# A recommender tower: pairs of two sample sets packed into four chunks, tables loaded in four parts, and first-layer pieces between transposes and Gram products

### Which function is being tuned?

```python
e = stack([tbl_f[ids[:, f]] for f in range(32)], axis=1)      # 512 x 32 x 256
dots = einsum('bnd,bmd->bnm', e, e)
h = concatenate([dots[:, iu, ju], dense_ctx], axis=1)          # pairs i < j: 512 x (496 + 16)
h = maximum(h @ W_top1 + b_top1, 0)                            # 512 -> 512
h = maximum(h @ W_top2 + b_top2, 0)                            # 512 -> 256
y = h @ W_top3                                                 # 256 -> 1
```

### What does the change do?

For the second and third set (spreads 2 to 5) the pairs are packed densely. Of each sample's symmetric 32x32 Gram matrix, the left 16 columns are copied by ScalarE, and VectorE then overwrites, by a mask, those entries that lie above the diagonal and within 16 of it with the entries of the right 16 columns. That gives 4 chunks of 128 rows, with reordered weights `w1_packed`; the 16 dense values are a fifth matmul of 16 rows. The copies are per 16 samples-by-chunk group: 16 copies of 32x64 on each of the two engines for a spread, and VectorE's wait for ScalarE's. The two sets' pieces go two to a step (steps 18 to 20 and 26 to 28), the first between the transposes and the Gram product, the second after it. A picked table arrives in four transfers. In steps below 16 the picking comes ahead of the Gram product; ScalarE's and VectorE's copies of dots move behind their part of the picking, and a spread's second half moves to the next step up to spread 5.

```diff
-    PLACE.setdefault(4 * n_ + (5 if n_ < 3 else 4), []).append((n_, 1))
+    PLACE.setdefault(4 * n_ + (5 if n_ < 6 else 4), []).append((n_, 1))
...
-PIECES = {8 * b_ + (10 if b_ == 0 else 9) + n_: (b_, n_) for b_ in range(3) for n_ in range(6)}
+PIECES = {10 + n_: (0, n_) for n_ in range(6)}
+PIECES |= {8 * b_ + 10 + n_ // 2: (b_, n_) for b_ in (1, 2) for n_ in (0, 2, 4)}
+
+PIECES_2 = {8 * b_ + 10 + n_ // 2: (b_, n_) for b_ in (1, 2) for n_ in (1, 3, 5)}
+PACKED_SETS = (1, 2)
+PACKED_SPREADS = range(2, 6)
...
+        def packed_slots(k, t, q, half):
+
+            at = UNIT * SPREADS[k][0] - PACKED_FROM + 4 * SLOTS * t
+            cols = FIELDS // 2 * half + SLOTS_Q * q
+            src = gram_ps[k % 2][FIELDS * t:FIELDS * (t + 1), :, cols:cols + SLOTS_Q]
+            dst = packed[FIELDS * q:FIELDS * (q + 1), :, at:at + 4 * SLOTS]
+            return dst, src.rearrange("i g j -> i j g")
...
-                sp.dma_start(raw[:, f % RAW, :, :], picked_tables[f]).then_inc(raw_here[f % RAW], 16)
+                for s in range(0, ROWS_EACH, 2):
+                    sp.dma_start(raw[:, f % RAW, s:s + 2, :],
+                                 picked_tables[f][:, s:s + 2, :]).then_inc(raw_here[f % RAW], 16)
...
+                if 6 <= n < 6 + SLOTS_Q:
+                    sp.dma_start(w1_packed[:, n - 6, :], w1_packed_in[:, n - 6, :]).then_inc(packed_here, 16)
+                if n == 10:
+                    sp.dma_start(w1_dense[:, :], w1_dense_in).then_inc(packed_here, 16)
...
             def place_dots(k, half):    # ScalarE
...
+                if k in PACKED_SPREADS:
+                    for t in (2 * half, 2 * half + 1):
+                        for q in range(STRIPS):
+                            last = act.activation(*packed_slots(k, t, q, 0), ACT.Copy)
+                        last.then_inc(bases_done, 1)
+                    return
...
             def place_dots(k, half):    # VectorE
...
+                if k in PACKED_SPREADS:
+                    for t in (2 * half, 2 * half + 1):
+                        dve.wait_ge(bases_done, STRIPS * (k - PACKED_SPREADS[0]) + t + 1)
+                        for q in range(STRIPS):
+                            dst, src = packed_slots(k, t, q, 1)
+                            mask = above[FIELDS * q:FIELDS * (q + 1), :].unsqueeze(2)
+                            last = dve.copy_predicated(dst, mask.to_broadcast([FIELDS, SLOTS_Q, 4 * SLOTS]), src)
...
+                if b in PACKED_SETS:
+                    for j in range(SLOTS_Q):
+                        pe.matmul(h1_ps(b, m), w1_packed[:, j, P * m:P * (m + 1)], packed[:, j, columns(b)],
+                                  start=(j == 0), stop=False)
+                    last = pe.matmul(h1_ps(b, m), w1_dense[:, P * m:P * (m + 1)], dense[:, columns(b)],
+                                     start=False, stop=True)
...
             for u in range(UNITS - 1):    # TensorE
                 transposes(u, range(gathered_parts(u)))
-                if u >= 1:
-                    gram(u - 1)
-                if u < PICKED_UNIT:
-                    pick(*divmod(u, CHUNKS))
...
+                if u < PICKED_UNIT:
+                    pick(*divmod(u, CHUNKS))
+                elif u in PIECES:
+                    if u == 18:
+                        pe.wait_ge(packed_here, 16 * (SLOTS_Q + 1))
+                    piece(*PIECES[u])
+                if u >= 1:
+                    gram(u - 1)
+                if u < PICKED_UNIT and u in PIECES:
+                    piece(*PIECES[u])
+                if u in PIECES_2:
+                    piece(*PIECES_2[u])
```

More of the change, by code:

```diff
@@ L45 @@
     PLACE.setdefault(4 * n_ + 4, []).append((n_, 0))
-    PLACE.setdefault(4 * n_ + (5 if n_ < 3 else 4), []).append((n_, 1))
+    PLACE.setdefault(4 * n_ + (5 if n_ < 6 else 4), []).append((n_, 1))
 PLACE[30] = [(7, 0), (7, 1)]
-PIECES = {8 * b_ + (10 if b_ == 0 else 9) + n_: (b_, n_) for b_ in range(3) for n_ in range(6)}
+PIECES = {10 + n_: (0, n_) for n_ in range(6)}
[3 more added lines that the diff above has]
+PACKED_SPREADS = range(2, 6)
+PACKED_FROM = UNIT * 8
+PACKED = UNIT * 16
+SLOTS_Q = FIELDS // 2 // STRIPS
 SINGLE = [(UNITS - 2, 0)]
@@ L66, in spread_of, with plain_until, build_program @@
     return next(k for k, (first, n) in enumerate(SPREADS) if first <= u < first + n)
+def plain_until(k):
+    return sum(1 for n in range(k) if n not in PACKED_SPREADS)
 def spreads_until(u):
     return sum(1 for first, n in SPREADS if first + n <= u)
-def build_program(nc, tables, ids, single_ids, picked_ids, slot_rows, picked_tables, dense_t, w1_in, b1_in, w2_in, b2_in, w3_in, y_out):
+def build_program(nc, tables, ids, single_ids, picked_ids, slot_rows, picked_tables, w1_packed_in,
+                  w1_dense_in, above_in, dense_t, w1_in, b1_in, w2_in, b2_in, w3_in, y_out):
     from contextlib import ExitStack
@@ L110, in build_program @@
         embT = sbuf("embT", [P, HELD, CHUNKS, UNIT, FIELDS])
-        dots = sbuf("dots", [P, JO, SAMPLES])
+        dots = sbuf("dots", [P, JO, SAMPLES - PACKED])
+        packed = sbuf("packed", [P, SLOTS_Q, PACKED])
+        dense = sbuf("dense", [DENSE, PACKED])
+        above = sbuf("above", [P, SLOTS_Q], int32)
+        w1_packed = sbuf("w1_packed", [P, SLOTS_Q, HIDDEN1])
+        w1_dense = sbuf("w1_dense", [DENSE, HIDDEN1])
         ident = sbuf("ident", [P, P])
@@ L133, in build_program @@
         w1_here = sem("w1_here")
+        packed_here = sem("packed_here")
+        above_here = sem("above_here")
+        bases_done = sem("bases_done")
         w2_here = sem("w2_here")
@@ L199, in columns @@
             first, n = BATCHES[b]
-            return slice(UNIT * first, UNIT * (first + n))
+            at = UNIT * first - (PACKED_FROM if b in PACKED_SETS else PACKED if b > 0 else 0)
+            return slice(at, at + UNIT * n)
+        def packed_slots(k, t, q, half):
[4 more added lines that the diff above has]
+            return dst, src.rearrange("i g j -> i j g")
         def spread(copy, k, t, q, *args):
@@ L207, in spread @@
             src = gram_ps[k % 2][FIELDS * t:FIELDS * (t + 1), 0:n_slots, JO * q + skip:JO * (q + 1)]
-            at = UNIT * first + n_slots * t
+            at = UNIT * first - (PACKED if k > 1 else 0) + n_slots * t
             dst = dots[FIELDS * q:FIELDS * (q + 1), skip:JO, at:at + n_slots]
@@ L239, in _ @@
             sp.wait_ge(emb_here[0][1], 16)
-            sp.dma_start(dots[0:FIELDS, 0, :], dense_t).then_inc(dense_here, 16)
+            sp.dma_start(dots[0:FIELDS, 0, 0:PACKED_FROM], dense_t[:, 0:PACKED_FROM]).then_inc(dense_here, 16)
+            sp.dma_start(dots[0:FIELDS, 0, PACKED_FROM:],
+                         dense_t[:, PACKED_FROM + PACKED:]).then_inc(dense_here, 16)
+            sp.dma_start(dense[:, :], dense_t[0:DENSE, PACKED_FROM:PACKED_FROM + PACKED]).then_inc(dense_here, 16)
             load_table(1)
@@ L282, in _ @@
         def _(act):
-            for s, dst, src in ((w3_here, w3, w3_in), (b1_here, b1, b1_in), (b2_here, b2, b2_in)):
+            for s, dst, src in ((above_here, above, above_in), (w3_here, w3, w3_in), (b1_here, b1, b1_in), (b2_here, b2, b2_in)):
                 act.dma_start(dst[:, :], src).then_inc(s, 16)
@@ L294, in split_table @@
             def split_table(f):
-                act.wait_ge(raw_here[f % RAW], 16 * (f // RAW + 1))
+                act.wait_ge(raw_here[f % RAW], 16 * (ROWS_EACH // 2) * (f // RAW + 1))
                 if f >= SPLIT:
@@ L355, in _, with clip_of @@
             split_table(0)
+            def clip_of(b, n):
+                if n < M1:
+                    clip_piece(b, n)
+                elif n == M1:
+                    clip_h2(b)
+                else:
+                    take_y(b)
             for u in range(UNITS - 1):
                 take_embT(u)
-                for k, half in PLACE.get(u, ()):
-                    place_dots(k, half)
                 if u < PICKED_UNIT:
@@ L364, in _ @@
                     take_pick(f, c)
[L365 to L372, removed]
+                elif u in PIECES:
+                    clip_of(*PIECES[u])
+                for k, half in PLACE.get(u, ()):
+                    place_dots(k, half)
+                if u < PICKED_UNIT and u in PIECES:
+                    clip_of(*PIECES[u])
+                if u in PIECES_2:
+                    clip_of(*PIECES_2[u])
                 if u == 29:
@@ L453, in place_dots @@
                 dve.wait_ge(gram_done, first + n)
-                for q in range(STRIPS):
-                    last = spread(dve.tensor_copy, k, 2 + half, q)
+                if k in PACKED_SPREADS:
[5 more added lines that the diff above has]
+                            last = dve.copy_predicated(dst, mask.to_broadcast([FIELDS, SLOTS_Q, 4 * SLOTS]), src)
+                else:
+                    for q in range(STRIPS):
+                        last = spread(dve.tensor_copy, k, 2 + half, q)
                 if half == 1:
@@ L476, in _ @@
```

(38 more changed lines are left out.)

### What did one profiled run look like?

One profiled execution on the slowest core, in us unless ns is written; L12 is line 12 of the kernel. 1 busy time (PEld: TensorE's weight loads), 2 busy tenths in 40 slices (PEclk: granted clock), 3 DMA queues, 4 the chain that ended last, 5 costly groups with the idle time before them and its releaser, 6 DMA issues.

```text
span 168.4 us, 7065 instructions
## 1 busy us (share of the span) xinstructions
PE 138.7 (82%) x2944; PEld 123.2 (73%) x2944; DVE 89.2 (53%) x245; ACT 74.2 (44%) x180; POOL 108.3 (64%) x116
## 2 busy tenths in 40 slices
PE   0042989829988892999999997999977999997995
PEld 0032978729978791999999986999866899476874
DVE  2098567718987594734974028218247138053531
ACT  0062347218662581532853336228335236176441
POOL 3777777777777777777777777777777777200000
PEclk9999999996999999599999999999999999999998
DMA  3956998897969678683433433433433333200000
GB/s 41 279 190 223 372 379 254 289 376 203 350 236 257 240 193 307 144 346 101 121 95 99 123 101 103 122 99 103 120 97 106 117 100 109 82 6 4 4 0 0
DMA packets 9987, 27.34 MB, mean 162 GB/s; under 512 B 2914, under 2 KB 4195, under 8 KB 8932
## 3 DMA queue, kind: packets, MB, share of 16 engines
q0 software_dynamic: 5328, 14.56, 28.2%
q1 hardware_dynamic: 4196, 12.33, 22.0%
q10 hardware_dynamic: 432, 0.00, 0.1%
HBM read 26.88 MB, written 0.00 MB: 160 GB/s over the span
## 4 chain that ended last, share of the span: by engine, by line
PE 53%; POOL 25%; issue 9%; DMA 6%; DVE 3%; ACT 2%; ACTq 0%
POOL emb L276 25%; PE mlp_ps L569 14%; PE gram_ps L530 9%; PE embT_ps L513 8%; PE mlp_ps L544 8%; DMA emb<-in_tables,rows 5%; PE mlp_ps L616 5%; PE embT_ps L616 2%; PE embT_ps L589 2%; DVE dots L210 2%; PE mlp_ps L581 2%; DMA ids_sb<-in_ids 1%; PE embT_ps L603 1%; ACT dots L210 1%; PE mlp_ps L628 1%
## 5 line engine op out<-in xcount | busy, mean ns | idle before, releaser
L276 POOL DMA_INDIRECT emb<-in_tables,rows x111 | 107.8, 971 | 35.4 <-issue 32.3
L513 PE MATMUL embT_ps<-ident,emb 128*128 128x128 f32 x222 | 32.6, 283 | 19.6 <-DMA emb<-in_tables,rows 19.6
L217 DVE COPY embT<-embT_ps 128x512 f32<-128x512 f32 (+1 forms) x32 | 20.0, 624 | 52.3 <-PE embT_ps L513 52.1
L513 PEld LDWEIGHTS embT_ps<-ident,emb 128*128 128x128 f32 x222 | 26.0, 146 | 21.9 <-issue 11.2
L544 PE MATMUL mlp_ps<-onehot,high 128*128 128x256 f32 x128 | 36.8, 319 | 3.9 <-DVE low L437 3.8
L544 PE MATMUL mlp_ps<-onehot,low 128*128 128x256 f32 x128 | 34.7, 303 | 0.0
L544 PEld LDWEIGHTS mlp_ps<-onehot,high 128*128 128x128 f32 x128 | 27.3, 213 | 5.2 <-DVE low L437 4.3
L530 PE MATMUL gram_ps<-embT 128*32 128x32 f32 x2048 | 27.4, 201 | 1.0 <-issue 0.9
L530 PEld LDWEIGHTS gram_ps<-embT 128*32 128x32 f32 x2048 | 23.0, 111 | 7.2 <-issue 6.3
L544 PEld LDWEIGHTS mlp_ps<-onehot,low 128*128 128x128 f32 x128 | 27.4, 214 | 0.0
L217 ACT ACTIVATE embT<-embT_ps 128x512 f32<-128x512 f32 (+1 forms) x32 | 17.5, 546 | 19.5 <-PE embT_ps L513 19.3
(11 more groups left out here) (39 smaller groups left out, 48.5 us busy)
## 6 DMA issues: line engine op xcount, KB each, us to landing
raw<-in_tables SPq DMA_DIRECT2D x8, 1024.0 KB, 8.0
w<-in_w SPq DMA_DIRECT2D x8, 256.0 KB
emb_single<-in_tables SPq DMA_DIRECT2D x128, 1.0 KB
emb<-in_tables,rows POOLq DMA_INDIRECT x111, 4.0
picked_sb<-in_picked_ids SPq DMA_DIRECT2D x8, 128.0 KB, 5.5
w<-in_w SPq DMA_DIRECT2D x1, 512.0 KB
ids_sb<-in_ids SPq DMA_DIRECT2D x1, 68.0 KB, 2.0
dots<-in_dense_t SPq DMA_DIRECT2D x1, 64.0 KB, 2.6
```

The lines of the kernel that those rows point to most:

```text
L217: return copy(dst, src, *args)
L276: pool.indirect_dma_start(emb[:, u % RING, g, :], None, tables, bass.IndirectOffsetOnAxis(rows[:, g, u:u + 1], 0),).then_inc(emb_here[u % ...
L513: last = pe.transpose(embT_ps[u % 2][c][:, g, :], src[:, P * c:P * (c + 1)], ident[:, :])
```

### What were the times without the change?

| | |
|---|---|
| time, median of 3 runs | 170.83 us (168.93 to 172.46) |
| profiled execution: its time, and its span | 170.24 us, 168.4 us |
| TensorE matmuls busy | 138.7 us (82%) |
| VectorE busy | 89.2 us (53%) |
| ScalarE busy | 74.2 us (44%) |
| GpSimd busy | 108.3 us (64%) |
| chain that ended last, largest shares | PE 53%, POOL 25%, issue 9%, DMA 6% |
| TensorE's waits for gathered rows | 19.6 us in 6 waits |
| moved by DMA | 27.34 MB |

### What did the forecast say?

It took GpSimd's gathers to bound TensorE, so most of 8 us saved becomes waits; moving 1.98 us of layer two to step 28 starts L581 2.1 us earlier, tail unchanged: 168.7 us, from 166.0 to 171.6.

### What happened to the run time?

Slower: a run takes 11.4% more time than it did.

The changed kernel takes 191.28 us (188.4 to 195.29, median of 4), the kernel before 171.25 us in the same comparison. The ratio is 1.114, with a 95% interval from 1.079 to 1.150: slower, by about 20 us. Times are medians of all executions; ratios leave out executions disturbed by a lower clock than their like.

What follows compares the result with a forecast made beforehand.

Steps and rivals of the forecast that it cites:

- waits for dots: TensorE's waits before first-layer pieces: most of their 2.1 us may go, beside 6.1 us saved by eight pieces.
- waits for gathers: TensorE before unit 29: most of the 8 us saved should turn into waits for GpSimd's gathers, which the change doesn't speed up.
- the sum: Step 28: transposes end about 137.2, layer two 139.2, Gram product 139.9, eight copies, L581 at 142.2: 2.1 us earlier.
- a slack of a few microseconds: First half, with tables in four loads and more weights: slack absorbs any delay, so nothing is counted for it.
- a first-layer piece: TensorE: from 16 instructions to 10, a piece falls from 2.03 to 1.27 us; eight save 6.1 us.
- The gathers' pace and end: GpSimd, 119.9 to 143.8 us: 20 gathers, one every 1.26 us, each landing 2.8 us after issue, not sped up.
- the tail behind step 30: End of the kernel: the tail behind the batch at L581 stays as it was.
- the limit by gathers: Second half: TensorE is already within about a microsecond of the gathers, unit 29's landing at 140.3 us.
- the rows that the prediction has landing at 136.5: Gather of unit 28, which lands at 136.5 us; step 28's transposes then end at about 137.2.
- The strongest way to a slower kernel: Twice as many predicated copies take 0.6 us, not 0.287, holding back evictions and a piece; with delayed first half, 174.5 us.

### Why was the prediction wrong?

**The main cause.** The copies that fill the packed rows take two engines in turn, and they end 3.75 and 3.55 us after TensorE asks for the first piece of each packed set. Behind each stand TensorE's clock is granted at 0.50, the 1.2 GHz level, for 18 and about 10 us, although TensorE then shows no gap. With 15 useless matmuls laid into each stand, the clock stays at 1.00 and the kernel takes 179.46 and not 191.28 us. Each measured against its own runs of the kernel before, the loss shrinks from 20.0 to 9.6 us: about half of it is half clock (by the spans of the profiled executions 13.0 of 19.9). With the tables in one load as well the loss is 2.3 us, so the four loads cost another 7.3 (by the spans 4.1). This account leaves the stands themselves, 7.3 us, in the kernel. Taken off the other way, they come first: with half the copies and no hand-over between the engines, but still four loads, TensorE waits 1.3 us for the packed rows, the clock stays at 1.00, and the kernel takes 171.93 us, 2.1 above its runs of the kernel before. So the stands with the half clock behind them are some 18 of the 20 us. The parts make more than 20 together, because the change also gains: by the spans, the clock's 13.0, the stands' 7.3 and the loads' 4.1, less 3.1 of shorter pieces (below) and the 2.1 of waits for dots that are gone, is 19.2 of the 19.9, an estimate.

**The step that failed.** The forecast, 168.7 us and within 2%, took the packed rows to be ready when TensorE came for them: it said that most of the 2.1 us of waits for dots might go, and that what TensorE saved would turn into waits for gathers. It counted the copies' durations and not their order. In fact the waits grew to 7.3 us, because VectorE had to begin behind ScalarE and do its 16 copies between evictions, while the Gram product that could have filled the time now stood behind the piece. The new order without the packing made TensorE wait 2.1 us in two stands, as before; it is the packing on top of it that made them long. And no term of the sum held the clock. The trace of before showed its price (two pieces of the chain: start us, length us, what; then windows of TensorE: window, length, busy time and instructions, granted clock, DMA share, GB/s):

```profile
68.17 3.55 PE mlp_ps L544 x16
...
75.07 2.10 PE mlp_ps L544 x16
```

```profile
66.00:68.00 2.00, 1.17 (x66) 0.99 0.46 139
68.00:70.00 2.00, 2.00 (x23) 0.50 0.58 155
70.00:72.00 2.00, 2.00 (x14) 0.65 0.79 178
72.00:74.00 2.00, 2.00 (x21) 1.00 1.05 430
```

TensorE stood for gathered rows until 66.8 us, its clock was 0.50 from 68 to 70 us, and 16 picking matmuls that took 2.10 us elsewhere took 3.55. The Trainium skill, "TensorE: Matmul & The Clock Gate" (HAM oscillation), tells of a kernel in which waits throttle TensorE again and again and half of the throttled time is lost; the trace roughly agrees: some 28 us at half clock, half of which is 14, and the filling gave back 10 to 13.

**The four loads.** The prediction gave the first half "a slack of a few microseconds", for which it had no row, and counted nothing for the loads and weights. Step 16 began 3.1 us later than before. In the five measured kernels with four loads, the changed one and four variants of it, step 18 began at 105.35 to 107.35 us; in the two with one load for each table, at 101.31 and 101.67, though the extra weights were loaded there too. That is 4 to 6 us, from the four loads alone. Four issues of about 0.45 us each take the place of one in SyncE's queue, and the last table was asked for at 78.1 and not at 71.6 us. With four loads and no extra weights it was asked for at 77.08.

**The pieces.** From 16 to 10 instructions, a first-layer piece of 2.03 us was to become one of 1.27. The 2.03 is busy time and holds the tail that overlaps the next operation: from its start to the next operation's, a piece of before took 1.89 us (107.75 to 109.64). With the clock kept up a packed piece took 1.50 us (112.11 to 113.61), with the two instructions of the 16 dense rows taking 0.41 of it. So a saving of 0.39 and not 0.76 us, for eight pieces 3.1 and not 6.1. At half clock a piece took about 2.7 us, more than the longer one of before.

**What held.** The gathers' pace and end were unchanged (119.7 to 143.6 us), and the tail behind step 30 stayed at 20.5 us. But the limit by gathers, on which the sum was built, needs TensorE to arrive early, and in step 28 it came at 158.4 us, some 22 us after the rows that the prediction has landing at 136.5. Only with the stands filled and one load for each table did a trace show TensorE wait for gathered rows in this part again, 0.34 us in step 26.

**The slower side.** The strongest way to a slower kernel was named as predicated copies of 0.6 us, and 174.5 us. A copy took 0.225 us, less than the 0.287 of the plain ones, which have twice the columns. It was the number of the copies and their place in the chain, not the length of one, that made TensorE stand.

### What carries over to other kernels?

Before work is moved forward on the engine that limits the kernel, find when its last input is written and what else the engine could do until then; here a stand of some 3.6 us cost that time, and the half clock behind it an estimated 5 to 9 us more, half of the 10 and 18 us that it lasted. To tell the two apart, fill the stand with matmuls nobody needs: if the time falls though the wait stays, it was the clock. Splitting a transfer in four to let others through also quadruples the issues, here about 0.45 us each, in a queue that may itself set the pace.

### What was not expected of the hardware?

The length of the half clock. In the kernel before, TensorE worked again from 66.8 us, and the half clock was over by 72: 0.50 from 68 to 70 us, 0.65 to 72, then 1.00. After the change it lasted 18 us, while TensorE was busy for 18.00 of 18.00 us with packed pieces, transposes and Gram products (the profile models the ends of matmuls, so this means that no gap is seen). With one load for each table, the same work behind the two stands ran at half clock for about 7 and 17 us; in an execution in which VectorE's copies no longer followed ScalarE's it was 10 us, from 111 to 121, again fully busy, as these windows show (window, length, busy time, granted clock, DMA share, GB/s):

```profile
108.00:111.00 3.00, 0.40 (x4) 0.98 0.37 116
111.00:121.00 10.00, 10.00 (x100) 0.50 0.37 107
121.00:123.00 2.00, 2.00 (x74) 0.97 0.41 100
```

What ended it, these runs don't show. The Trainium skill, "TensorE: Matmul & The Clock Gate" (Part 1), puts the cost of the ramp at under 1% of a typical kernel's span. Here the clock fell again behind stands in the middle of the kernel, and by the measurement, which decides, that cost 10 us or more of 171, some 6%. With the new order alone, without the packing, the stands were 1.1 us and the clock stayed at 1.00; behind each of the four traced stands of 3.5 us and more ahead of packed pieces it fell, and so it did behind the two of 2.60 and 2.29 us.
